# Graph attention with residual and LayerNorm: second scores of dense chunks spread by TensorE instead of broadcast transfers

### What does this kernel compute?

```python
h = x @ W
s1, s2 = h @ attn[:256, 0], h @ attn[256:, 0]
e = leaky_relu(s1[:, None] + s2[None, :], negative_slope=0.2)
e = where(adj > 0, e, -9e15)
y = x + elu(softmax(e, axis=1) @ h)
out = layernorm(y, axis=-1)          # no scale, no shift, eps 1e-5
```

### What was edited?

The broadcast transfer of each chunk is gone. TensorE makes the same values in PSUM with eight FP32 matmuls per chunk: s2 as a 64 x 128 tile is the moving operand, and one column of the identity, broadcast to 128 columns, the stationary one, so that row r of s2 comes out on all partitions. VectorE's masked maximum reads PSUM, in two halves of 512 columns. The penalty moves from the end of the step after the load to between the two counts of the step after that, and the exponential, the turn, its copy and the sum move one step later. The closing broadcast of all of s2 moves from the end of every execution into the branch for rows left over. Some buffers are shared anew, and the gather of x for the second round comes after the first round's store.

```diff
-            sp.wait_ge(packed, HALVES)
-            sp.wait_ge(extras_stored, 32)
-            sp.wait_ge(mid_stored, 32)
-            sp.dma_start(s2_all, s2_row.rearrange("t p -> (t p)").partition_broadcast(P)).then_inc(s2_loaded, 16)
-            sp.wait_ge(s2_loaded, 16)
             for b in range(2):
                 sp.wait_ge(out_stored[b], 16 * (G // 2))
...
+            def mid_spread_s2(x):
+                c, s = x % MC, chunk_step(x)
+                if x == 0:
+                    pe.wait_ge(mean_h_copied, 1)
+                    pe.wait_ge(s2_copied, 1)
+                pe.wait_ge(mid_masked, x)
+                pe.wait_ge(mid_copied, 2 * turns_by(s))
...
+                for t in range(MW // P):
+                    row = c * (MW // P) + t
+                    done = nc.tensor.matmul(xT_ps[t // 4][:, (t % 4) * P:(t % 4 + 1) * P],
+                                            ident[0:T, row:row + 1].broadcast_to([T, P]), s2T,
+                                            start=True, stop=True)
+                done.then_inc(mid_spread, 1)
...
             def mid_mask(x):
...
-                dve.wait_ge(mid_s2_loaded, 16 * (x + 1))
+                dve.wait_ge(mid_spread, x + 1)
                 dve.memset(gate[:, 7:8], 0.0)
-                dve.tensor_tensor_reduce(mid_logit, mid_s2, mid_logit, 1.0, -3.0e38, ALU.subtract, ALU.max, mid_max)\
-                    .then_inc(mid_masked, 1)
+                for b in range(2):
+                    half = mid_logit[:, b * MW // 2:(b + 1) * MW // 2]
+                    done = dve.tensor_tensor_reduce(half, xT_ps[b][:], half, 1.0, -3.0e38, ALU.subtract, ALU.max,
+                                                    mid_max[:, b:b + 1])
+                    done.then_inc(mid_half_masked if b == 0 else mid_masked, 1)
...
             def mid_load(x):
...
-                act.dma_start(mid_s2, s2_row.rearrange("t p -> (t p)")[cols].partition_broadcast(P))\
-                    .then_inc(mid_s2_loaded, 16)
-                if x < MC:
-                    if x >= 1:
-                        act.wait_ge(mid_exped, x)
-                    act.dma_start(mid_adj, adj_tiles[:, 0, cols]).then_inc(mid_adj_loaded[0], 16)
+                act.dma_start(mid_adj, adj_tiles[:, 0, x * MW:(x + 1) * MW]).then_inc(mid_adj_loaded[0], 16)
...
             def mid_pieces(s):            # ScalarE
-                for x in chunk_at(s - 5):
+                for x in chunk_at(s - 6):
                     mid_copy(x)
-                for x in chunk_at(s - 3):
+                for x in chunk_at(s - 4):
                     mid_exp(x)
                 for x in chunk_at(s - 2):
                     mid_slope(x)
-                for x in chunk_at(s - 1):
-                    mid_penalise(x)
...
                 if s < T:
                     count(2 * s)
+                for x in chunk_at(s - 2):
+                    mid_penalise(x)
+                if s < T:
                     count(2 * s + 1)
...
             def mid_gather(x):            # GpSimd
                 c = x % MC
-                pool.wait_ge(mid_exped, x)
+                pool.wait_ge(mid_logged, x)
...
+            def load_s2():
+                pool.wait_ge(mid_stored, 32)
+                pool.dma_start(s2_all, s2_row.rearrange("t p -> (t p)").partition_broadcast(P)).then_inc(s2_loaded, 16)
+
-            rounds(pool, n, None, dense_round)
+            rounds(pool, n, load_s2, dense_round)
```

More of the change, by code:

```diff
@@ L60, in sb @@
             return ctx.enter_context(nc.sbuf_tensor(name, shape, dt))
-        smalls = sb("smalls", [P, 218], F32)
+        smalls = sb("smalls", [P, 220], F32)
         taken = [0]
@@ L136, in gat_resnorm @@
         y_flat = Y[:].rearrange("p b u d -> p (b u d)")
-        s2T = y_flat[0:T, 0:P]
         mean_row = y_flat[0:1, P:P + DA]
@@ L181, in gat_resnorm @@
         MW = N // MID_CHUNKS
-        mid_adj = WORK[:, N // 2:N // 2 + MW].bitcast(I32)
         mid_logit = WORK[:, N // 2:N // 2 + MW]
-        mid_s2 = WORK[:, N // 2 + MW:N // 2 + 2 * MW]
+        mid_slope_z = WORK[:, N // 2 + MW:N // 2 + 2 * MW]
+        mid_adj = mid_slope_z.bitcast(I32)
         mid_probs = WORK[:, N // 2 + 2 * MW:N // 2 + 3 * MW]
@@ L188, in gat_resnorm @@
         mid_sum = mid_rows[:, 0:D]
-        mid_x = mid_rows[:, D:2 * D]
+        s2T = mid_rows[0:T, D:D + P]
         mid_y = mid_rows[:, 2 * D:3 * D]
@@ L195, in gat_resnorm @@
         mid_before = mid_e[:, P:2 * P]
-        MT = 32
-        MG = 8
-        mid_marks = mid_rows[:, D:3 * D].bitcast(BF16).rearrange("p (t q) -> p t q", t=MG)
+        MT = MID_TILES - 1
+        MG = 6
+        mid_marks = mid_rows[:, D + P:D + P + MG * P // 2].bitcast(BF16).rearrange("p (t q) -> p t q", t=MG)
         lists = sb("lists", [P, P + 3 * MT], BF16)
@@ L203, in gat_resnorm @@
         mid_s1 = small(2)
-        mid_max = small(1)
+        mid_max = small(2)
         mid_top = small(1)
@@ L213, in gat_resnorm @@
         mid_p = small(1)
+        mid_rden = small(1)
         mid_next = small(3, U32)
@@ L275, in gat_resnorm @@
         mid_adj_loaded = [sem(f"mid_adj_loaded{r}") for r in range(2)]
-        mid_s2_loaded = sem("mid_s2_loaded")
+        mid_spread = sem("mid_spread")
         mid_penalty = sem("mid_penalty")
+        mid_half_masked = sem("mid_half_masked")
         mid_masked = sem("mid_masked")
+        mid_floored = sem("mid_floored")
         mid_max_steps = sem("mid_max_steps")
@@ L307, in gat_resnorm @@
         mid_list_steps = sem("mid_list_steps")
-        mid_rows_loaded = sem("mid_rows_loaded")
+        mid_s1_loaded = sem("mid_s1_loaded")
+        mid_x_loaded = sem("mid_x_loaded")
         mid_s1_ready = sem("mid_s1_ready")
@@ L373, in finish_step, with spreads_by, turns_by @@
         def finish_step(r):
-            return chunk_step(MC * r + MC - 1) + 6
+            return chunk_step(MC * r + MC - 1) + 7
+        def spreads_by(s):
+            return len([x for x in range(2 * MC) if chunk_step(x) < s])
+        def turns_by(s):
+            return len([x for x in range(2 * MC) if chunk_step(x) + 5 <= s])
         def round_at(s):
@@ L434, in load_half, with store @@
                 sp.dma_start(ADJ[:, q % 4, :], adj_tiles[:, q // 2, half:half + HW]).then_inc(adj_loaded[q % 4], 16)
+            def store(j):
+                sp.wait_ge(normed, 2 * (j + 1))
+                sp.dma_start(out_tiles[:, GROUP * j:GROUP * (j + 1), :], Y[:, j % 2, :, :])\
+                    .then_inc(out_stored[j % 2], 16)
             sp.dma_start(Waug[:, :, 0:D], W.rearrange("(c p) d -> p c d", p=P)).then_inc(params_loaded, 16)
@@ L445, in _ @@
             load_x(2)
[L446 to L449, removed]
             for q in range(4, HALVES):
@@ L558, in _ @@
             nc.tensor.transpose(xT_ps[0][0:T, 0:P], S12[:, :, 1], ident[:]).then_inc(s2_turned, 1)
+            def mid_spread_s2(x):
[5 more added lines that the diff above has]
+                pe.wait_ge(mid_copied, 2 * turns_by(s))
+                for r in range(2):
+                    if finish_step(r) + 1 <= s:
+                        pe.wait_ge(mid_agg_copied, r + 1)
+                for t in range(MW // P):
[4 more added lines that the diff above has]
+                done.then_inc(mid_spread, 1)
             def mid_turn(x):
@@ L562, in mid_turn @@
                 pe.wait_ge(mid_copied, 2 * x)
[L563 to L566, removed]
+                pe.wait_ge(mid_masked, spreads_by(chunk_step(x) + 5))
+                if x >= MC:
                     pe.wait_ge(mid_agg_copied, 1)
@@ L587, in mid_turn_agg @@
                 pe.wait_ge(mid_copied, 2 * MC * (r + 1))
+                pe.wait_ge(mid_masked, spreads_by(finish_step(r) + 1))
                 for c in range(C):
@@ L617, in mid_pieces @@
             def mid_pieces(s):
-                for x in chunk_at(s - 4):
+                for x in chunk_at(s - 5):
                     mid_turn(x)
-                for x in chunk_at(s - 5):
+                for x in chunk_at(s - 6):
                     mid_sums(x)
@@ L625, in mid_pieces @@
                     mid_project(r)
+                for x in chunk_at(s):
+                    mid_spread_s2(x)
                 if s == MID_TILES:
@@ L650, in _ @@
             pe.wait_ge(heavy_noted, 2)
-            pe.wait_ge(s2_copied, 1)
-            nc.tensor.transpose(xT_ps[0][0:T, 0:P], heavy[:], ident[:]).then_inc(turned, 1)
+            pe.wait_ge(mid_list_steps, 1)
+            nc.tensor.transpose(list_ps[0:T, 0:P], heavy[:], ident[:]).then_inc(turned, 1)
             pe.wait_ge(dense_consts, 7)
             pe.wait_ge(turned_copied, 1)
-            nc.tensor.matmul(xT_ps[1][:, 0:T], heavyT, before[0:T, 0:T], start=True, stop=False)
-            nc.tensor.matmul(xT_ps[1][:, 0:T], before, heavy_in_row.broadcast_to([P, T]),
+            nc.tensor.matmul(list_ps[:, P:P + T], heavyT, before[0:T, 0:T], start=True, stop=False)
+            nc.tensor.matmul(list_ps[:, P:P + T], before, heavy_in_row.broadcast_to([P, T]),
```

(68 more changed lines are left out.)

### What did one profiled run look like?

The page is one execution under the profiler, slowest core; times in us unless marked ns, Lnnn a source line. Parts: engine busy times, 40 slices in busy tenths (PEclk is TensorE's granted clock), DMA queues, the critical chain, the costliest instruction groups (busy, mean ns, idle before and its releaser), DMA issues. The chain is left out here.

```text
span 886.2 us, 10111 instructions
## 1 busy us (share of the span) xinstructions
PE 581.7 (66%) x2385; PEld 348.2 (39%) x2385; DVE 610.8 (69%) x2337; ACT 574.5 (65%) x531; POOL 608.9 (69%) x694
## 2 busy tenths in 40 slices
PE   6588985566883858757777277665766758487640
PEld 4466661232451424434434134342433424254330
DVE  4256652576996758779986577778679678487772
ACT  3035536767975968877777397575976949498410
POOL 4486426777788676788847768788777876667741
PEclk9799998877898878989889788878889879799755
DMA  8999998999999999999999889999999999899405
GB/s 332 397 405 403 377 373 329 404 407 392 403 414 417 418 415 413 415 417 416 415 417 379 345 341 417 418 351 401 381 418 420 413 397 400 339 413 409 153 23 219
DMA packets 65295, 332.76 MB, mean 375 GB/s; under 512 B 19558, under 2 KB 38215, under 8 KB 48720
## 3 DMA queue, kind: packets, MB, share of 16 engines
q1 hardware_dynamic: 36320, 289.68, 80.0%
q0 software_dynamic: 25456, 29.79, 10.1%
q10 hardware_dynamic: 3456, 12.58, 3.8%
HBM read 357.37 MB, written 17.14 MB: 423 GB/s over the span
## 5 line engine op out<-in xcount | busy, mean ns | idle before, releaser
L1453 POOL DMA_INDIRECT GATH<-haug,ids x448 | 474.8, 1060 | 130.4 <-issue 125.8
L1269 ACT ACTIVATE WORK<-ADJ 128x4096 bf16<-128x4096 int32 x128 | 461.7, 3608 | 121.1 <-PE pk L519 74.7
L519 PE MATMUL pk<-WORK,D 128*128 128x512 bf16 x1024 | 293.1, 439 | 204.4 <-ACT WORK L1269 204.0
L519 PEld LDWEIGHTS pk<-WORK,D 128*128 128x128 bf16 x1024 | 103.2, 108 | 374.5 <-ACT WORK L1269 250.2
L530 PE MATMUL acc<-GATH,diag 128*128 128x256 f32 x512 | 140.4, 423 | 45.8 <-DVE diag L808 45.6
L530 PEld LDWEIGHTS acc<-GATH,diag 128*128 128x128 f32 x512 | 106.5, 213 | 80.5 <-DVE diag L808 60.3
L1312 ACT ACTIVATE WORK<-WORK,smalls 128x1024 f32<-128x1024 int32 x16 | 18.4, 1147 | 104.1 <-DMA WORK<-in_adj_dram,smalls 71.6
L505 PE MATMUL acc<-Waug,GATH 128*128 128x258 f32 x256 | 66.1, 403 | 12.2 <-DVE GATH L735 12.2
L818 DVE SCALAR_TENSOR_TENSOR PART<-GATH,smalls,PART 128x256 f32<-128x256 f32 x128 | 62.1, 485 | 4.5
L802 DVE RECIPROCAL smalls<-smalls 128x1 f32<-128x1 f32 x64 | 10.1, 158 | 77.2 <-ACT smalls L1278 76.3
L505 PEld LDWEIGHTS acc<-Waug,GATH 128*128 128x128 f32 x256 | 48.9, 198 | 24.9 <-issue 17.0
(11 more groups left out here) (177 smaller groups left out, 715.5 us busy)
## 6 DMA issues: line engine op xcount, KB each, us to landing
ADJ<-in_adj_dram SPq DMA_DIRECT2D x128, 2048.0 KB, 13.9
haug<-GATH POOLq DMA_DIRECT2D x32, 258.0 KB, 8.4
WORK<-s_row ACTq DMA_DIRECT2D x16, 512.0 KB, 10.5
out_dram<-Y SPq DMA_DIRECT2D x32, 256.0 KB, 12.2
GATH<-haug,ids POOLq DMA_INDIRECT x448, 8.5
X<-in_x_dram SPq DMA_DIRECT2D x1, 4096.0 KB, 33.0
WORK<-in_adj_dram ACTq DMA_DIRECT2D x8, 512.0 KB, 13.7
WORK<-s_row SPq DMA_DIRECT2D x1, 4096.0 KB, 11.8
```

Of the source, the lines that this page charges most:

```text
L519: done = nc.tensor.matmul(pk[s % PKS][:], D16[:, k, :], A16[:, q % 2, k * BW:(k + 1) * BW], start=(half == 0 and k == 0), stop=(half == 1 ...
L1269: act.activation(A16[:, q % 2, :], ADJ[:, q % 4, :], ACT.Relu, scale=HALF_SCALE if q % 2 else 1.0, accum_out=degree[:, q // 2, q % 2:q % 2 ...
L1453: pool.indirect_dma_start(out=GATH[:, r, k * DA:(k + 1) * DA], out_offset=None, in_=haug, in_offset=bass.IndirectOffsetOnAxis(ap=ids[:, t ...
```

### What were the times without the change?

| | |
|---|---|
| time, median of 3 runs | 887.17 us (886.31 to 889.92) |
| profiled execution: time, span | 888.37 us, 886.2 us |
| PE, its weight loads, DVE, ACT, POOL busy | 66%, 39%, 69%, 65%, 69% of the span |
| granted TensorE clock, mean | 0.853 |
| moved by the transfers | 332.76 MB, mean 375 GB/s |
| queue of the sync engine | 289.68 MB, 80.0% of 16 engines' span |
| queue of ScalarE (chunk loads) | 12.58 MB, 3.8% |
| queue of GpSimd (gathers) | 29.79 MB, 10.1% |

### What happened to the run time?

The edit saved 2.9% of the run time.

The changed kernel takes 861.28 us (median of 4; 860.82 to 865.51) beside 887.08 us for the kernel before: 25.8 us less, ratio 0.9714 (95% interval 0.9677 to 0.9752). The profiled execution has a span of 859.1 us instead of 886.2, 27.1 less.

A forecast was written before the change was run, and what follows sets the result against it. The prediction took transfers to bound the middle, and a wait for the closing broadcast to lengthen the end. Its sum was 887.2 - 10.1 - 20.2 - 7 + 3 = 853 us, 8 times in 10 between 839 and 871.

The forecast's parts named there:

- The closing broadcast's 10.1 us come off the end whole: End of the kernel: moving the sync engine's closing 4,096 KB load into the leftover-rows branch saves its whole 10.1 us wait.
- The sixteen broadcasts are worth their bytes at the full rate, 20.2 us: Middle, bound by transfers: removing sixteen 512 KB broadcasts, 8.4 MB, at 415 GB/s saves 20.2 us.
- The later penalty gives back part of those waits, 7 us: Second round of chunks: a penalty one count later removes part of ScalarE's waits for gathered adjacency, 7 of 21 us.
- TensorE's matmuls, the split reduction and the later finish cost 3 us: Middle: 128 short FP32 matmuls, mostly in PE's idle time, two smaller reductions and a finish one step later add 3 us.
- It would end slower, about 915 us, if TensorE held up the packing: Middle: in-order TensorE delays packing and ScalarE's counting by all 57.8 us, giving about 915 us; chance of slower 0.05.
- close behind the transfers: Middle: GpSimd's 118.2 us of issuing beside its busy time leave little idle, so more than 7 us from waits isn't likely.

### Why the forecast held, and where its sum was off

The main cause of the gain is the traffic taken out of a stream that the transfers bound. From 150 us to ScalarE's last count the kernel before moved data at 397 GB/s for 682.7 us, the changed one at 398 GB/s for 659.2: 23.5 us less at the same rate, with the transfers busy 0.99 of both stretches. Leaving out fifteen of the sixteen 512 KB broadcasts of the second scores (and with them those chunks' scores), with nothing else changed, took the kernel from 886.15 to 873.50 us. ScalarE's waits for the chunk's adjacency, the other candidate, were worth 4.3 us when moving the penalty alone took 70.9 us of them away; 28.0 us of them went along with the broadcasts, by that price (an estimate) under 2 of the 12.7 us. TensorE's new work cost nothing that could be measured.

The Trainium skill says in "HBM Reference", section "Specifications (TRN2)", that a core streaming alone measures about 425 GB/s, bounded by its 16 DMA engines. The trace agrees roughly: the best slices of the stream hold 416 to 420 GB/s here.

Point by point:

- *The closing broadcast's 10.1 us come off the end whole.* This step failed. GpSimd's drain at the close of the program, 7.3 us from 876.0 us, ran beside that transfer, and without the transfer it ends last. With the closing load alone moved into its branch the end fell from 10.1 to 7.5 us, filled by the drain; that kernel took 881.35 us instead of 886.15, more than the 2.6 us of the end, and where the rest lies isn't known. In the changed kernel the drain took 5.4 us, and the end is 4.5 us shorter. The 5.6 us that did not come make up most of the 8 us by which 853 us was too low.
- *The sixteen broadcasts are worth their bytes at the full rate, 20.2 us.* The mechanism was right, the size too large for this term alone. Fifteen of them left out brought 12.7 us where 7.86 MB at 397 GB/s would be 19.8, and the stream then ran at 394 GB/s. It was slower in the second round of chunks alone (382 against 388 GB/s from 460 to 780 us), where ScalarE still stood 67.8 us waiting for the gathered adjacency. That these waits lower the rate is likely: with the penalty alone moved, 70.9 us of them went, the same bytes ran at 401 GB/s, and the kernel was 4.3 us faster (interval 3.1 to 6.8). The rates by themselves don't show it, since two executions of an unaltered stream had 397 and 399.
- *The later penalty gives back part of those waits, 7 us.* Right within 3 us: alone it was worth 4.3 us, and put back where it was in the changed kernel it cost about 5, which isn't clear of noise. It is worth little beside the waits for the chunk's adjacency that it removes (104.1 to 33.2 us when it is moved alone): ScalarE's waits for the streamed tiles grew from 31.3 to 79.9 us at the same time, so most of the waiting only changed its transfer. With the closing load, the broadcasts and the early penalty all gone the stream was 22.8 us shorter at 398 GB/s, beside 15.1 us without the broadcasts alone and 6.2 with the later penalty alone. The two add up, within the 3.1 us by which two executions of an unaltered stream differed.
- *TensorE's matmuls, the split reduction and the later finish cost 3 us.* Nearly nothing. The matmuls took 33.7 us of TensorE, and doing each twice left the time at 860.37 us. A kernel with the three other parts and no such matmul had the same stream, 659.9 us. The tail, from ScalarE's last count to GpSimd's last instruction, grew by 0.9 us; it was 1.3 us longer in the kernel with only the closing load moved, so the 0.9 can't be put down to the later finish.
- *It would end slower, about 915 us, if TensorE held up the packing.* Refuted by the doubled matmuls: 31.0 us more of TensorE and no change of the time.

So the middle was forecast at 27.2 - 3 = 24.2 us and came to 23.5 - 0.9 = 22.6; the end was forecast at 10.1 and came to 4.5. The traces' sum is 27.1 us of span, the medians' 25.8.

The total is partly luck. The stream's two gains were put at 27.2 us and came to 22.8 without the new matmuls, and the 3 us set against them were hardly needed: the two misses offset each other. And 1.9 us at the end come from the changed kernel's shorter drain, which the forecast doesn't hold.

What stays open: why GpSimd's drain is 5.4 us in the changed kernel and its two variants and 7.3 us in all those built on the kernel before. No run takes the two families apart. Open too is whether GpSimd, which the forecast had close behind the transfers, is the next limit: in the 659.2 us of the changed kernel's stream it was busy for 508.0 and stood 122.1 between two transfers (issue), and no run frees it.

### What carries over to other kernels?

When a wait stands at the very end, look for what else is still running beneath it before booking it as gain: the next thing to end may be only a little earlier, and the drains at the close of the program, 5.4 to 7.3 us on GpSimd here, are not in the engines' busy time. In a stream bound by transfers, price a removed transfer by its bytes at the stream's own mean rate, and then check whether the rate holds: here it fell a little, and 12.7 us came of 19.8. A wait that goes away is worth less than its length when the engine then waits for another transfer: 70.9 us of waits were worth 4.3. Where an engine has idle time in its program order, rebuilding data there instead of moving it can cost nothing, as TensorE's 33.7 us did.

### What was not expected of the hardware?

GpSimd's drain at the close of the program lasted 7.262 to 7.265 us in the kernel before and its variants and 5.383 to 5.385 us in the changed one and its variants, although the last instruction before it was a 0.2 us addition and its last indirect transfer was issued some 10 us earlier (866.4 and 876.0 us in the kernel before); TensorE's drain took 0.07 us there. The length repeats to 3 ns within each family of programs.

Spreading a 64 x 128 FP32 tile's row over 128 partitions with a stationary operand of step zero took 256 matmul records of 0.283 us for 128 matmuls, two for each, 33.7 us busy in all.
